# Freeing and summing gathered rows by half chunks in a four-layer graph network kernel

## The chip, the cores and the metric

One core of one Trainium2 chip. The metric is device time in microseconds (us) of one launch; lower is better.

## What is computed

Four graph layers run one after the other on 6,250 nodes of 256 features and 100,000 edges: graph attention with 8 heads, a SAGE block of two convolutions, a second attention block (8 heads of 64, then one head of 256), and an attention layer with 4 heads and self loops. Each takes the layer's result plus its input through a layer norm. Every layer has the same costly core, shown here for the first:

```python
s = leaky_relu(scores_src[src] + scores_trg[trg], 0.2)
exp_s = exp(s - max(s))
attn = exp_s / (segment_sum(exp_s, trg, N)[trg] + 1e-16)
out = segment_sum(proj[src] * attn[:, :, None], trg, N)
```

So for each edge a row of a table in HBM is gathered by the edge's source, scaled by a weight for each head, and added to its target's sum. The SAGE convolutions do the same without weights.

## The kernel before, in words

After a prologue that sorts the edges into tiles of 128 edges, the kernel runs `edge_phase` six times. They are called passes 1 to 6 here: attention with 8 heads (`mode="gat"`), two SAGE sums (`"sum"`), the block with 8 heads of 64 (`"neg"`, rows of 520 floats), its one-head layer (`"neg"`), and the last layer (`"shift"`). Passes 1, 2, 3 and 6 go over 208 chunks, passes 4 and 5 over 220. A chunk is `C = 4` tiles of 128 edges. A tile holds edges of one block of 128 target nodes in passes 1, 2, 3 and 6 (`G = 1`, so `GC = 4` sums in a chunk); in passes 4 and 5 two tiles share a block (`G = 2`, so `GC = 2` sums in a chunk).

All engines run the same loop over chunks, each in its own order, tied by semaphores:

- GpSimd (POOL in the profile) issues four indirect gathers for a chunk, one for a tile, into `rows[:, u % R]` (line 999). `R` buffers of a chunk each are there: 5 in passes 1, 2, 3 and 6, 4 in pass 4, 8 in pass 5. Before chunk n it waits until all sums of chunk n - R are done (line 994), and for the chunk's slots (line 996).
- VectorE (DVE) in its step n adds the sums of chunk n - 2 from PSUM into the accumulator (`add_sums`, line 1226) interleaved with the weighing of chunk n's tiles (`weigh`, line 1216, or 1214 for one head), then builds `turned` for chunk n + 2 (line 1185) and takes the scores of chunk n + 1 (`score_steps`, line 1198 first), for which it waits for that chunk's gathered rows. After each chunk it may do a piece of the node work of the batch before (the classes `Sage`, `Heads` and so on: projections, layer norms).
- TensorE (PE) in its step n does `sums(n - 1)`: for each tile one fp32 product of a one-hot matrix with the weighed rows (line 1112; the profile counts each as two matmuls), then `own_scores(n + 2)` (line 1091), which waits for `turned` of chunk n + 2, then a piece of node work.
- ScalarE (ACT) takes the exponentials (line 1025), builds one-hot matrices in some passes, and in pass 4 weighs the fourth tile of each chunk (line 1019).
- SyncE (SP) loads slots and node numbers ahead; its waits on `summed` (line 968) are not touched.

The order on each engine is the order in which the code of its block issues. In the passes with weights PE waits once for the whole chunk (`weighted`, line 1098, which DVE raises at line 1263 after its last tile), and `summed` rises by one with each of the chunk's `GC` sums (line 1115).

```python
if not below(n, R):
    pool.wait_ge(m.summed, g0 + GC * (n - R + 1))
pool.wait_ge(m.slots_in[u % S], in_slots(i, u))
pool.sem_inc(m.pool_passed, 1)
for j in range(C):
    pool.indirect_dma_start(...)
```

No engine waits for `pool_passed`.

Of the kernel before, what the change touches and what calls it, by code (L numbers as in the profile page):

```python
# [29 lines left out]
C = 4  # L30
# [44 lines left out]
class Tally:  # L75
# [26 lines left out]
    def next(self):  # L102
        self.n += 1
        return self.value + self.n
# [49 lines left out]
def below(n, limit):  # L154

    return isinstance(n, int) and n < limit
# [696 lines left out]
def edge_phase(nc, m, way, table, width, feat, heads, own, mode, then, ring=None, build=None, step=None):  # L853
# [7 lines left out]
    R, RO = ring or W.R, W.R  # L861
# [14 lines left out]
    with sc:  # L876
# [41 lines left out]
        def in_slots(i, u):  # L918
            return slots_at[u % S] + 16 * (U // S * i + u // S + 1)
# [22 lines left out]
        with nc.Block() as block:  # L942
# [44 lines left out]
            @block.gpsimd  # L987
            def _(pool):
                def body(i, count):
                    for u in range(count):  # L990
                        n = U * i + u
                        if not below(n, R):

                            pool.wait_ge(m.summed, g0 + GC * (n - R + 1))

                        pool.wait_ge(m.slots_in[u % S], in_slots(i, u))
                        pool.sem_inc(m.pool_passed, 1)
                        for j in range(C):
                            pool.indirect_dma_start(  # L999
                                rows[:, u % R, j, :], None, T,  # L1000
                                bass.IndirectOffsetOnAxis(ap=slots[:, u % S, j, 0:1], axis=0)).then_inc(m.gathered[u % R], 16)

                loop(pool, body)
                for u in range(CHUNKS - R, CHUNKS):
                    pool.wait_ge(m.gathered[u % R], gathered_at[u % R] + 16 * C * (u // R + 1))
                if node is not None:
                    node.end_pool(pool)
# [66 lines left out]
            @block.tensor  # L1074
            def _(pe):
                if node is not None:
                    node.engine["pe"] = pe
                regs = [pe.alloc_register(f"pe_block{q}_{table}") for q in range(GC * LC)] if weights else []

                def load_blocks(start):  # L1080
                    pe.reg_load(regs, m.block_of[way][0:1, bass.ds(start, GC * LC)])
                    return [pe.snap(r, min_val=0, max_val=NB - 1) for r in regs]

                def own_scores(n, u, blocks):
                    pe.wait_ge(m.turned_built, w0 + n + 1)
                    if not below(n, 2):

                        pe.wait_ge(m.scored, w0 + n - 1)
                    for j in range(C):
                        for k in range(3):  # L1090
                            last = pe.matmul(ps_own[u % 2][:, j * 8:j * 8 + own], turned[:, u % 2, j * P:(j + 1) * P],  # L1091
                                             own3[:, bass.ds(blocks[j // G], 1), k, :],
                                             start=(k == 0), stop=(k == 2))
                    last.then_inc(m.own_scored, 1)

                def sums(n, i, u):
                    if weights:
                        pe.wait_ge(m.weighted, w0 + n + 1)
                        if act_onehot:
                            pe.wait_ge(m.onehot_built, c0 + n + 1)  # L1100
                        if act_tiles:
                            pe.wait_ge(m.act_weighted, at["act_weighted"] + n + 1)
                    else:
                        pe.wait_ge(m.onehot_built, c0 + n + 1)
                        pe.wait_ge(m.gathered[u % R], in_rows(i, u))
                    for q in range(GC):
                        k = GC * n + q
                        if not below(k, SUMS):

                            pe.wait_ge(m.added, g0 + k - SUMS + 1)  # L1110
                        for j in range(G):
                            last = pe.matmul(ps_sum[(GC * u + q) % SUMS][:, 0:summed_cols], onehot[:, u % RO, G * q + j, :],  # L1112
                                             rows[:, u % R, G * q + j, 0:summed_cols],
                                             start=(j == 0), stop=(j == G - 1))
                        last.then_inc(m.summed, 1)

                if weights:
                    first_blocks = load_blocks(2 * GC)
                    own_scores(0, 0, first_blocks)
                    own_scores(1, 1, first_blocks[GC:])  # L1120
                if build is not None:
                    half.open_sums(pe)

                def body(i, count):
                    steps = slot_steps(i, node and node.pe, node and node.setup_pe)
                    for u in range(count):
                        n = U * i + u
                        if weights and u % LC == 0:
                            blocks = load_blocks(GC * n + 4 * GC)
                        next(steps, None)  # L1130
                        if u > 0:
                            sums(n - 1, i, u - 1)
                        elif not is_first(i):
                            sums(n - 1, i - 1, U - 1)
                        if weights and not (isinstance(n, int) and n + 2 >= CHUNKS):
                            own_scores(n + 2, u + 2, blocks[GC * (u % LC):])
                        if hooked(n):
                            half.take_columns(pe, n, u)
                        next(steps, None)
                    rest_of(steps)  # L1140

                loop(pe, body)
                sums(CHUNKS - 1, BATCHES - 1, W.LAST - 1)
                if build is not None:
                    half.close_sums(pe)
                if node is not None:
                    rest_of(node.pe(BATCHES - 1))
                if build is not None:
                    half.turn_nodes(pe)

            @block.vector
            def _(dve):
# [34 lines left out]
                def score_steps(n, i, u):  # L1187

                    found = ps_own[u % 2][:, 0:C * 8].rearrange("p (c h) -> p c h", h=8)
                    r, s = mine[:, u % 2, :, 0:heads], score[:, u % 2, :, 0:heads]  # L1190
                    dve.wait_ge(m.own_scored, w0 + n + 1)
                    dve.wait_ge(m.gathered[u % R], in_rows(i, u))
                    if mode == "neg" and not below(n, 2):

                        dve.wait_ge(m.weighted, w0 + n - 1)
                        if act_tiles:
                            dve.wait_ge(m.act_weighted, at["act_weighted"] + n - 1)
                    yield m.vec_step, step_of(dve.tensor_tensor(r, found[:, :, 0:heads], rows[:, u % R, :, feat:feat + heads], ALU.add))  # L1198
                    if mode == "shift":
                        yield m.vec_step, step_of(dve.scalar_tensor_tensor(r, r, SLOPE, r, ALU.mult, ALU.max))  # L1200
                        dve.tensor_tensor(s, r, found[:, :, heads:2 * heads], ALU.subtract).then_inc(m.scored, 1)
                        return
                    last = dve.scalar_tensor_tensor(s, r, SLOPE, r, ALU.mult, ALU.max)  # L1203
                    if mode == "gat":
                        yield m.vec_step, step_of(last)
                        best = m.score_max[:].rearrange("p (c h) -> p c h", h=8)
                        last = dve.tensor_tensor(best, best, s, ALU.max)  # L1207
                    last.then_inc(m.scored, 1)
# [37 lines left out]
                def body(i, count):  # L1246
                    steps.turn(i)
                    node_steps = slot_steps(i, node and node.dve, node and node.setup_dve)
                    for u in range(count):
# [7 lines left out]
                        if weights:  # L1257
                            next(adds, None)
                            dve.wait_ge(m.exped, w0 + n + 1)
                            for j in range(C - act_tiles):  # L1260
                                last = weigh(u, j)
                                next(adds, None)
                            last.then_inc(m.weighted, 1)
                            rest_of(adds)
                            if not last_two:
                                build_turned(n + 2, i, u + 2)
                            scores = iter(()) if last_one else score_steps(n + 1, i, u + 1)
                            done = next(scores, None)
                        else:
                            next(adds, None)  # L1270
# [1642 lines left out]
```

## Time and profile before

| what | us |
|---|---|
| median of 3 runs | 8205.78 (8199.59 to 8214.57) |
| the profiled execution | 8226.54 |
| its span, first to last instruction | 8224.1 |
| POOL busy | 5447.9 |
| PE busy (matmul) | 6113.0 |
| DVE busy | 5986.3 |

The page of the profile gives busy time by engine, groups of instructions by line, and waits. In a row of a group the numbers after the bar are busy us, mean ns of one, and the idle time of the engine just before them with what ended most of it. In a row of the timeline the first two numbers are start and length in us; the bracket is the idle time before it and what ended it. "issue" is idle time for which the profile shows no releaser. L999 is line 999.

### The profile page before, as it was taken

Reading aid. Unit: us, or ns where it says so; the run is one execution under the profiler, and the core shown is the slowest. Engines: PE = TensorE matmul, PEld = TensorE weight load, DVE = VectorE, ACT = ScalarE, POOL = GpSimd, SP = SyncE. Lnnn points to the kernel's source line nnn. Section 1 sums busy time; section 2 is a strip of 40 time slices with the busy share of each in tenths; the row PEclk is TensorE's granted clock in tenths of the full one; section 3 lists DMA queues with packets and bytes.
Section 4 is the critical chain, followed back from the end, with each engine's and each line's share of the span. In section 5 each row is a group of like instructions: output and inputs, shape, how many; then the busy total and the mean of one; then the engine's idle time right before and its main releaser. Section 6 shows DMA issues by size and latency. Waiting matters only on the chain. (4 is left out here: it accounts for less than half of the span.)

```text
span 8224.1 us, 145756 instructions
## 1 busy us (share of the span) xinstructions
PE 6113.0 (74%) x28965; PEld 3967.9 (48%) x28966; DVE 5986.3 (73%) x16638; ACT 3890.6 (47%) x10781; POOL 5447.9 (66%) x5385
## 2 busy tenths in 40 slices
PE   3685888884777876888885888888676776678886
PEld 2343555553555553555553344444455554455554
DVE  9996777766776775777775888788566665578887
ACT  1585444433665653555552444444344544344443
POOL 0576777770777775767772766677477776477775
PEclk6897777776999997999997989889777777677676
DMA  2002555562444444444454777678455557455555
GB/s 80 1 1 45 135 135 135 134 120 70 112 118 118 114 121 87 117 135 118 116 124 125 218 198 198 194 202 202 111 144 149 144 149 132 105 152 141 142 147 111
DMA packets 719731, 1048.56 MB, mean 127 GB/s; under 512 B 303180, under 2 KB 519756, under 8 KB 718924
## 3 DMA queue, kind: packets, MB, share of 16 engines
q0 software_dynamic: 281600, 792.78, 37.8%
q1 hardware_dynamic: 437324, 247.03, 11.8%
q8 instruction: 261, 4.28, 0.2%
q14 instruction: 546, 4.47, 0.2%
HBM read 969.66 MB, written 69.30 MB: 126 GB/s over the span
## 5 line engine op out<-in xcount | busy, mean ns | idle before, releaser
L999 POOL DMA_INDIRECT rows<-table,slots x5088 | 5064.8, 995 | 2250.2 <-issue 1483.6
L1112 PE MATMUL ps_sum<-rows,onehot 128*128 128x256 f32 (+3 forms) x10176 | 3669.2, 511 | 771.3 <-DVE acc L1226 309.5
L1112 PEld LDWEIGHTS ps_sum<-rows,onehot 128*128 128x128 f32 x10176 | 2216.6, 231 | 1702.7 <-issue 849.3
L1226 DVE TENSOR_TENSOR acc<-acc,ps_sum 128x256 f32 (+3 forms) x4208 | 1882.5, 447 | 929.6 <-PE ps_sum L1112 439.2
L1091 PE MATMUL ps_own<-sall,turned 128*128 x7776 | 579.1, 172 | 541.2 <-DVE turned L1185 534.5
L1091 PEld LDWEIGHTS ps_own<-sall,turned 128*128 128x128 bf16 x7776 | 473.9, 99 | 941.2 <-issue 839.6
L1039 ACT ACTIVATE apart<-iota_row,slots 128x128 f32<-128x128 f32 x2544 | 807.4, 388 | 7.6 <-issue 0.3
L1025 ACT ACTIVATE raw<-score 128x32 f32<-128x32 f32 (+1 forms) x440 | 96.6, 219 | 1336.0 <-DVE score L1203 1335.8
L285 PE MATMUL ps_part_half<-tiles_half,lanes_half 128*128 128x440 f16 x3200 | 700.4, 364 | 23.5 <-DVE tiles_half L165 21.7
L1216 DVE TENSOR_TENSOR rows<-rows 128x256 f32<-128x256 f32 x1664 | 697.2, 420 | 4.1 <-issue 3.4
L173 ACT ACTIVATE dist_half<-iota_row,neg_lane_by_src 128x128 f32<-128x128 f32 x1600 | 510.8, 390 | 399.9 <-PE ps_part_half L285 366.5
L177 ACT ACTIVATE lanes_half<-dist_half,code_by_src,neg_code_by_src 128x128 f32<-128x128 f32 x1600 | 659.0, 482 | 44.8
L1198 DVE TENSOR_TENSOR mine<-ps_own,rows 128x32 f32<-128x32 f32 (+2 forms) x856 | 149.4, 175 | 693.1 <-DMA rows<-table,slots 369.1
L165 DVE TENSOR_SCALAR tiles_half<-iota,tile_by_src 128x440 f16<-128x440 f16 x1600 | 508.9, 359 | 0.3
L285 PEld LDWEIGHTS ps_part_half<-tiles_half,lanes_half 128*128 128x128 f16 x3200 | 324.6, 102 | 326.2 <-issue 50.6
L1042 ACT ACTIVATE onehot<-apart,ones 128x512 f32<-128x512 f32 x636 | 459.1, 722 | 20.6
L1019 ACT ACTIVATE rows<-rows,raw 128x64 f32<-128x64 f32 x1760 | 443.4, 334 | 19.4 <-issue 15.1
L1168 DVE TENSOR_TENSOR onehot<-iota_row,slots 128x512 f32<-128x512 f32 x636 | 435.7, 685 | 21.6 <-PEq L942 13.3
L468 POOL DMA_INDIRECT scattered_by_dst<-acc x288 | 380.8, 1322 | 102.4 <-issue 102.4
L1216 DVE TENSOR_TENSOR rows<-rows,raw 128x512 f32<-128x512 f32 x660 | 435.7, 687 | 1.6 <-issue 1.3
L560 PE MATMUL sums_p<-tiles_p,lanes_p 128*128 128x416 f16 x2048 | 379.9, 341 | 60.3 <-DVE tiles_p L165 44.0
L1025 ACT ACTIVATE rows<-score,neg_bound 128x32 f32<-128x32 f32 x208 | 67.3, 324 | 602.7 <-DVE score_max L1207 602.7
(337 smaller groups left out, 5693.9 us busy)
## 6 DMA issues: line engine op xcount, KB each, us to landing
rows<-table,slots POOLq DMA_INDIRECT x5088
near<-nodes_by_src SPq DMA_DIRECT2D x440, 128.0 KB
near<-nodes_by_dst SPq DMA_DIRECT2D x416, 128.0 KB
acc<-table SPq DMA_DIRECT2D x147, 128.0 KB
slots<-slots_by_dst SPq DMA_DIRECT2D x832, 4.0 KB
table<-rows_sage_out SPq DMA_DIRECT2D x49, 260.0 KB
x<-acc SPq DMA_DIRECT2D x98, 128.0 KB
acc<-x SPq DMA_DIRECT2D x98, 128.0 KB
```

Source lines behind the costliest of these rows:

```text
L165: return dve.tensor_scalar(tiles, at_tile, edge.tile[:, bass.ds(col, 1)], None, ALU.is_equal)
L173: last = act.activation(dist[:, k, :], m.iota_row[:], ACT.Abs, bias=edge.neg_lane[:, bass.ds(col + k, 1)])
L177: last = act.activation(lanes[:, k, :], dist[:, k, :], ACT.Relu, bias=edge.code[:, bass.ds(col + k, 1)], scale=edge.neg_code[:, bass.ds(co ...
L285: last = pe.matmul(self.ps[part][:, 0:HALF[1]], part_of(self.lanes[:, u % 2, :, :], k, part), self.tiles[:, u % 2, k, :], start=False, sto ...
L999: pool.indirect_dma_start(rows[:, u % R, j, :], None, T, bass.IndirectOffsetOnAxis(ap=slots[:, u % S, j, 0:1], axis=0)).then_inc(m.gathere ...
L1019: last = act.activation(r, r, ACT.Copy, scale=raw[:, u % 2, j, h:h + 1])
L1039: last = act.activation(apart[:, j, :], m.iota_row[:], ACT.Abs, bias=nodes[:, u % S, j, 1:2], scale=-1.0)
L1042: act.activation(onehot[:, u % RO, :, :], apart[:], ACT.Relu, bias=m.ones[:, 0:1], scale=-1.0).then_inc(m.onehot_built, 1)
L1091: last = pe.matmul(ps_own[u % 2][:, j * 8:j * 8 + own], turned[:, u % 2, j * P:(j + 1) * P], own3[:, bass.ds(blocks[j // G], 1), k, :], st ...
L1112: last = pe.matmul(ps_sum[(GC * u + q) % SUMS][:, 0:summed_cols], onehot[:, u % RO, G * q + j, :], rows[:, u % R, G * q + j, 0:summed_cols ...
L1216: return dve.tensor_tensor(r, r, wide(w.rearrange("p (h w) -> p h w", w=1), [P, heads, hw]), ALU.mult)
L1226: dve.tensor_tensor(place, place, ps_sum[(GC * u + q) % SUMS][:, 0:summed_cols].rearrange("p (b w) -> p b w", b=1), ALU.add).then_inc(m.ad ...
```

## The change

GpSimd's wait on `summed` and the `pool_passed` increment move from before the chunk into the loop over its four tiles: before tiles 0 and 2, each time for the two tiles that are about to be overwritten. The wait for slots now stands ahead of them. `weighted` now counts by two for each chunk: VectorE raises it after tile 1 and after its last tile; TensorE waits for the first count before its first sum and for the second (and ScalarE's `act_weighted`, in pass 4) before the sum at `GC // 2`. VectorE's own wait on `weighted` is rewritten to the same moment as before.

```diff
-                        if not below(n, R):
-                            pool.wait_ge(m.summed, g0 + GC * (n - R + 1))
                         pool.wait_ge(m.slots_in[u % S], in_slots(i, u))
-                        pool.sem_inc(m.pool_passed, 1)
                         for j in range(C):
+                            if j % 2 == 0:
+                                if not below(n, R):
+                                    pool.wait_ge(m.summed, g0 + GC * (n - R) + (j + 2) // G)
+                                pool.sem_inc(m.pool_passed, 1)
                             pool.indirect_dma_start(
...
                     if weights:
-                        pe.wait_ge(m.weighted, w0 + n + 1)
                         if act_onehot:
                             pe.wait_ge(m.onehot_built, c0 + n + 1)
-                        if act_tiles:
-                            pe.wait_ge(m.act_weighted, at["act_weighted"] + n + 1)
...
                     for q in range(GC):
                         k = GC * n + q
+                        if weights and q == 0:
+                            pe.wait_ge(m.weighted, 2 * (w0 + n) + 1)
+                        if weights and q == GC // 2:
+                            pe.wait_ge(m.weighted, 2 * (w0 + n) + 2)
+                            if act_tiles:
+                                pe.wait_ge(m.act_weighted, at["act_weighted"] + n + 1)
...
-                        dve.wait_ge(m.weighted, w0 + n - 1)
+                        dve.wait_ge(m.weighted, 2 * (w0 + n - 1))
...
                             for j in range(C - act_tiles):
                                 last = weigh(u, j)
+                                if j in (C // 2 - 1, C - act_tiles - 1):
+                                    last.then_inc(m.weighted, 1)
                                 next(adds, None)
-                            last.then_inc(m.weighted, 1)
```

## Rows read from the trace of the kernel before

**Rows 1.** The page, busy time by engine: us, share of the span, instructions
```profile
PE 6113.0 (74%) x28965; PEld 3967.9 (48%) x28966; DVE 5986.3 (73%) x16638; ACT 3890.6 (47%) x10781; POOL 5447.9 (66%) x5385
```

**Rows 2.** Groups of instructions, the gathers, one row for each pass, 1 to 6
```profile
L999 POOL DMA_INDIRECT rows<-table,slots x832 | 807.9, 971 | 278.5 <-issue 233.4 <-POOLq L419 25.3 <-PE ps_sum L1112 19.8
L999 POOL DMA_INDIRECT rows<-table,slots x832 | 808.5, 972 | 447.0 <-issue 247.1 <-POOLq L1698 193.8 <-PE ps_sum L1112 6.1
L999 POOL DMA_INDIRECT rows<-table,slots x832 | 826.4, 993 | 383.0 <-issue 242.7 <-PE ps_sum L1112 70.5 <-POOLq L942 69.9
L999 POOL DMA_INDIRECT rows<-table,slots x880 | 943.2, 1072 | 511.7 <-issue 251.6 <-PE ps_sum L1112 146.4 <-POOLq L942 113.8
L999 POOL DMA_INDIRECT rows<-table,slots x880 | 853.1, 969 | 357.0 <-issue 273.1 <-POOLq L942 72.6 <-PE ps_sum L1112 10.4
L999 POOL DMA_INDIRECT rows<-table,slots x832 | 825.8, 993 | 273.0 <-issue 235.7 <-PE ps_sum L1112 29.0 <-POOLq L942 8.3
```

**Rows 3.** Timeline of POOL in pass 1, across the border of two chunks
```profile
905.37 0.94 POOL L999 DMA_INDIRECT rows<-table,slots  x1 [0.30 <-issue]
906.62 0.95 POOL L999 DMA_INDIRECT rows<-table,slots  x1 [0.30 <-PE ps_sum L1112]
907.87 0.95 POOL L999 DMA_INDIRECT rows<-table,slots  x1 [0.30 <-issue]
```

**Rows 4.** Timeline of POOL in pass 4, four of its late gathers
```profile
4468.71 1.42 POOL L999 DMA_INDIRECT rows<-table,slots  x1 [11.23 <-PE ps_sum L1112]
...
5233.39 1.42 POOL L999 DMA_INDIRECT rows<-table,slots  x1 [7.78 <-PE ps_sum L1112]
...
5340.75 1.42 POOL L999 DMA_INDIRECT rows<-table,slots  x1 [7.59 <-PE ps_sum L1112]
...
5768.61 0.94 POOL L999 DMA_INDIRECT rows<-table,slots  x1 [1.60 <-PE ps_sum L1112]
```

**Rows 5.** Timeline of pass 4, PE and POOL while node work runs
```profile
5545.56 3.60 PE L1112 MATMUL ps_sum<-rows,onehot 128*128 128x512 f32 x8
...
5549.31 1.99 PE L1980 MATMUL step_y_per_head<-w_per_head,xT_per_head 128*128 128x258 f32 x8
...
5550.00 1.41 POOL L999 DMA_INDIRECT rows<-table,slots  x1 [0.84 <-PE ps_sum L1112]
...
5551.13 0.60 PE L1965 MATMUL step_x_per_head<-ident,e_per_head 128*128 128x128 f32 x4
...
5551.57 3.60 PE L1112 MATMUL ps_sum<-rows,onehot 128*128 128x512 f32 x8
```

**Rows 6.** Timeline of DVE in pass 4, the score step after two late gathers
```profile
5242.33 0.19 DVE L1198 TENSOR_TENSOR mine<-ps_own,rows 128x32 f32<-128x32 f32 x1 [3.23 <-DMA rows<-table,slots]
...
5350.06 0.19 DVE L1198 TENSOR_TENSOR mine<-ps_own,rows 128x32 f32<-128x32 f32 x1 [1.78 <-DMA rows<-table,slots]
```

**Rows 7.** Waits of pass 4: us in total, times, longest us
```profile
PE ps_own L1091 <- DVE turned L1185: 183.3, 83, 20.1
...
DVE mine L1198 <- issue: 77.7, 54, 4.4
DVE mine L1198 <- DMA rows<-table,slots: 51.1, 43, 4.4
...
PE ps_sum L1112 <- ACT rows L1019: 19.9, 7, 6.7
```

**Rows 8.** The gathers of pass 3, who waited for them: us, times
```profile
  PE ps_sum L1112: 8.9, 3
```

**Rows 9.** Timeline of POOL in pass 6, three of five late gathers
```profile
7346.92 0.94 POOL L999 DMA_INDIRECT rows<-table,slots  x1 [1.69 <-PE ps_sum L1112]
...
7505.44 0.94 POOL L999 DMA_INDIRECT rows<-table,slots  x1 [3.35 <-PE ps_sum L1112]
...
7980.18 1.00 POOL L999 DMA_INDIRECT rows<-table,slots  x1 [1.87 <-PE ps_sum L1112]
```

**Rows 10.** Line 1226, its sequencer's register operations: ns min/median/max
```profile
L1226 DVEq FUSED_REGOPS  x4208: 57/57/71, 790.7 to 8182.4; - x192
```

## The prediction, made before the changed kernel was run

> **What bounds the kernel now.** I read the page's busy times first [rows 1]. No engine is full: PE 74%, DVE 73%, POOL 66%. These are averages over the prologue, six passes over the edges and the work between them, so I took the groups of instructions in the window of each pass (772 to 1834, 2052 to 3115, 3183 to 4324, 4437 to 5779, 5851 to 6989 and 7066 to 8158 us) and looked at the gathers, whose waits the change touches [rows 2]. In each row the idle time put down to "issue" is 230 to 275 us, about 0.30 us for each gather. The timeline shows why: in pass 1 a gather lasts 0.95 us and the next begins 0.30 us later, every time, at the border of two chunks as inside one [rows 3]. So gathers start 1.25 us apart, and 832 of them need 832 x 1.25 = 1040 us; the window of pass 1 has 1062. POOL sets passes 1, 2 and 5 alone. By the spans POOL would be free for 279 us of pass 1 [rows 2] and an earlier release might win some of it; by the spacing there is nothing to win.
>
> The Trainium skill (Perfetto Trace Analysis, section GPSIMD Engine Instruction) says the same of such spans: time them "by the start-to-start spacing of consecutive instructions". The trace agrees, with 1.25 us throughout pass 1.
>
> What is left is the time in which a gather starts later than 0.30 us after the one before. The column "PE ps_sum" holds it together with the ordinary gaps of 0.30 us: pass 1 has 19.8 us, pass 2 6.1 and pass 5 10.4, all ordinary, while pass 3 has 70.5, pass 4 146.4 and pass 6 29.0 [rows 2]. Taking off 0.30 us for each of the 69, 100 and 60 entries leaves about 50, 116 and 11 us. These 177 us are all that an earlier release can reach.
>
> **The change, part by part. GpSimd's wait, pass 4.** I went through the gather rows of the pass one by one: 59 first gathers of a chunk are late, from 4468.71 to 5768.61 us, for 123 us beyond the ordinary gap (a few are put down to "issue", hence more than the 116) (the first and the last of them are in [rows 4]). Such a gather starts 0.84 us after the last sum of chunk n - 4 ends (the sums end at 5545.56 + 3.60 = 5549.16, the gather starts at 5550.00) [rows 5]. Eight matmuls take 3.60 us, so the two last tiles, four matmuls, take about 1.72 us. After the change the chunk's first two gathers need only the first two tiles, so the first may start 1.72 us sooner; the third gather comes 2.5 us (two spacings) after it and by then the last sums are done, so the second wait is free. The gain for one late chunk is thus the smaller of 1.72 us and its lateness. Of the 59, 22 are late by more than 1.72 us, which makes 22 x 1.72 = 37.8, and the other 37 sum to 21.3 us: 59 us at most.
>
> Not all of it shortens the pass, as the rows must also be wanted sooner. DVE's first score step is what waits for them: after two of the long stalls it waits 3.23 and 1.78 us for the rows [rows 6], and in the whole pass 77.7 + 51.1 = 129 us [rows 7]. Cutting each of the 59 gains to DVE's wait in the same chunk leaves 41 us, read from the same rows. Half of this, 20.8 us, lies where node work runs in places 20 to 27 of a batch of 32 chunks. There PE is full: sums 3.60, product 1.99 and transposes 0.60 us fill the 6.01 us from 5545.56 to 5551.57 [rows 5], so one early start is worth something at the head of such a run and nothing in the chunks after it. The heads are about six of 1.72, 10 us, and I drop the rest, 11. Pass 4: 41 - 11 = 30 us.
>
> **Pass 6.** Five of its gathers are late by more than a microsecond (three of them are in [rows 9]): 1.39, 3.05, 1.69, 3.08 and 1.57 us beyond 0.30. Cut at 1.72 they make 8.1; the rest is small. DVE waits for rows here too, but less, so I take 6. **Pass 3.** The stalls there are 50 us, but PE, which takes the rows directly, waited for gathers only 8.9 us in three places [rows 8]: PE and DVE are behind, and POOL's stall is their shadow. Bounds 0 and 9, I take 2, nearer to nothing because most of the 50 us comes in runs of equal stalls of 0.6 us.
>
> **TensorE's half.** PE's queue has `own_scores(n + 2)` ahead of `sums(n)`, and that waits for `turned` of chunk n + 2, which DVE builds after it has weighed the last tile of chunk n. So when PE comes to the first sum, both halves are long weighed; PE's wait that counts is the one for `turned`, 183.3 us in pass 4 [rows 7]. Splitting `weighted` frees nothing except for the last two chunks of the four passes with weights, where no own scores follow, perhaps 0.5 us each. In pass 4 the wait for ScalarE's tile moves behind the first sum: PE waited for it seven times, 19.9 us [rows 7], most of it at the pass's start. Nothing to 5 us; together I take 2.
>
> **What is added.** On POOL one more wait and one more `sem_inc` a chunk, 1272 chunks. At the chunk's border the two waits and the `sem_inc` stand today, and the gap is 0.30 us as everywhere [rows 3]: they fit in the spacing, and so should the pair before tile 2. I count nothing. The ends of this cost: 0, and 0.057 us a chunk if it is not covered, the nearest duration of a lone sequencer operation [rows 10], 73 us in all. Queued behind the new wait are only the chunk's last two gathers, which waited for the same sums before. PE's and DVE's extra waits and increments run beside matmuls of 0.45 and vector operations of 0.4 us; same ends, no cost taken. SP's loads, and its wait on `summed`, stay as they are. The slots' wait, now first, has been met long before.
>
> **The sum:** 30 + 6 + 2 + 2 = 40 us. The profiled execution, 8226.5 us, would become 8186.5; it lies 0.25% over the median, and I take the 40 us off the median: 8205.8 - 40 = 8166 us.
>
> **The rivals.** *More than that.* Each stall is critical somewhere later in its batch: all 59 us of pass 4, 8 of pass 6, 9 of pass 3, and 4 for the rest, 80 us: 8126. For it: DVE's waits for rows in pass 4, 129 us, leave room. Against: the full PE of [rows 5].
>
> *Absorbed.* PE or DVE takes the earlier rows no earlier, as in pass 3; only one long stall in a batch tells, 7 x 1.72 = 12 us: 8194.
>
> *Contention.* Late gathers of pass 4 last 1.42 us where others take 0.94 [rows 3, 4], and its mean is 1072 ns against 971 in pass 1 [rows 2]: what runs on DVE at that moment lengthens them. Started sooner, they meet other DVE work. If the 59 lose another 0.47 us each, 28 us go: 8194 too; if they lose the 0.47 that they pay now, it is 28 us more gain, and 8138. A rule bears on this: the Trainium skill (SBUF — State Buffer, section Who interferes with whom) has a VectorE instruction with two SBUF inputs contend with a GpSimd instruction that reads SBUF. By that rule the weighing and adding of pass 4 are the cause, and they run wherever a gather is put, so that the mean would stay at 1072 ns and my sum with it.
>
> *Slower: the added pair costs.* Its place is the gap before the third gather of each chunk in passes 1, 2 and 5, where POOL is never waiting for anything and each nanosecond lengthens the pass. At 57 ns the 1272 chunks lose 73 us against 40 gained: 8206 + 33 = 8239. It decides from 40 / 1272 = 31 ns on. Against it stands the equal gap of [rows 3]; for it, that three instructions may fit where a fourth and a fifth in the same 5 us do not.
>
> *It doesn't do what it says:* this is so for the TensorE half, as worked out above, and costs the forecast nothing.
>
> **How the numbers follow.** Forecast, 8145 to 8185: 0.54. More: 0.20. Absorbed: 0.13. Contention against it: 0.06. Slower: 0.07. The first two are faster by over 0.2% (16 us, about what a measurement of this kernel can tell from no change), and a little of the absorbed case: 0.76. Within it: 0.17. Slower: 0.07. The range reaches from the rival with all stalls to the absorbed one and a little over, 8124 to 8197, and leaves out the slower one and the outer tails.
>
> **What would show each step.** Right: in pass 4 the gathers' idle time behind PE falls from 146 us to about 100, and stalls under 1.7 us are nearly gone; pass 4's window is about 30 us shorter, pass 6's about 6; passes 1, 2 and 5 keep their length within 2 us and the gap before every third gather is 0.30 us; PE's wait for `turned` stays. Wrong: a gap of 0.35 us or more before third gathers (slower); stalls gone but DVE's wait for rows in pass 4 hardly below 129 us less its share (absorbed); gathers of pass 4 with a mean over 1100 ns (contention); the third gather late in its turn, if the second half of a chunk's sums comes more than 2.5 us after the first.

## The result and the profile after

The changed kernel takes 8159.36 us (median of 4, 8151.11 to 8160.38) against 8207.77 us for the kernel before (median of 4): a ratio of 0.9938, with a 95% interval of 0.9926 to 0.9951. That is 48 us less, inside the predicted range and 8 us beyond the predicted 40.

The busy line of the page moves little. The profiled execution took 8159.5 us (span 8157.7).

```profile
PE 6049.8 (74%) x28965; PEld 3930.3 (48%) x28966; DVE 5977.0 (73%) x16638; ACT 3890.2 (48%) x10781; POOL 5472.3 (67%) x5385
```

The groups of the gathers answer to [rows 2], pass 1 to 6 again (L1112 is now L1115; lines up to 1091 kept their numbers):

```profile
L999 POOL DMA_INDIRECT rows<-table,slots x832 | 806.5, 969 | 278.7 <-issue 207.0 <-PE ps_sum L1115 46.3 <-POOLq L419 25.3
...
L999 POOL DMA_INDIRECT rows<-table,slots x832 | 808.5, 972 | 447.5 <-issue 210.9 <-POOLq L1702 194.2 <-PE ps_sum L1115 42.4
...
L999 POOL DMA_INDIRECT rows<-table,slots x832 | 828.2, 995 | 373.6 <-issue 208.8 <-PE ps_sum L1115 96.8 <-POOLq L942 68.0
...
L999 POOL DMA_INDIRECT rows<-table,slots x880 | 965.5, 1097 | 438.7 <-issue 256.4 <-POOLq L942 114.3 <-PE ps_sum L1115 67.9
...
L999 POOL DMA_INDIRECT rows<-table,slots x880 | 855.5, 972 | 358.3 <-issue 244.8 <-POOLq L942 73.6 <-PE ps_sum L1115 26.8
...
L999 POOL DMA_INDIRECT rows<-table,slots x832 | 825.7, 992 | 261.8 <-issue 207.5 <-PE ps_sum L1115 46.0 <-POOLq L942 8.3
```

Read the total of the idle time here and not its split. In pass 1 "PE ps_sum" went from 19.8 to 46.3 us and "issue" from 233.4 to 207.0, while the total stayed (278.5, 278.7): there are twice as many waits, and more ordinary gaps of 0.30 us are put down to them. The totals that moved are pass 3 (383.0 to 373.6), pass 4 (511.7 to 438.7) and pass 6 (273.0 to 261.8).

From the start of a pass's first gather to the end of its last, in us (from the gathers' records in the two traces):

| pass | before | after | measured | predicted |
|---|---|---|---|---|
| 1 | 1061.0 | 1059.9 | -1.1 | 0 |
| 2 | 1061.6 | 1061.8 | +0.2 | 0 |
| 3 | 1139.6 | 1133.7 | -5.9 | -2 |
| 4 | 1341.2 | 1289.9 | -51.3 | -30 |
| 5 | 1137.5 | 1140.2 | +2.7 | 0 |
| 6 | 1090.5 | 1079.3 | -11.2 | -6 |

The profiled executions differ by 67 us and the medians by 48. The profile of before lies 19 us over its median, that of after on it, so the table flatters the change by about that much; two runs below that still free whole chunks have 1335 us for pass 4.

In pass 4 the waits that answer to [rows 7] (us in total, times, longest):

```profile
PE ps_own L1091 <- DVE turned L1188: 166.1, 88, 20.3
...
DVE mine L1201 <- DMA rows<-table,slots: 42.1, 37, 3.3
...
DVE turned L1188 <- DMA near<-nodes_by_src: 26.4, 8, 5.9
...
PE ps_sum L1115 <- DVE acc L1229: 18.1, 5, 6.7
DVE mine L1201 <- issue: 17.5, 23, 2.0
```

Two of them before:

```profile
DVE turned L1185 <- DMA near<-nodes_by_src: 11.1, 6, 2.7
PE ps_sum L1112 <- DVE acc L1226: 7.0, 1, 7.0
```

DVE's wait for gathered rows fell from 128.8 to 59.6 us. PE's wait for `turned` hardly moved (183.3 before). Its wait for ScalarE's tile, 19.9 us before, is no longer listed, but those 19.9 us were not all won: the wait for VectorE's accumulation ahead of the same sums grew from 7.0 to 18.1 us, and the stall in the next section is put down to the one before (6.65 us) and to the other after (6.37 us).

One wait grew. VectorE waits for the node numbers `near`, from which it builds `turned`, for 26.4 us in place of 11.1. The two other kernels below that free whole chunks have 8.4 and 14.8 us, the second profile of the change 28.0. Most of it is five waits of 3.7 to 5.9 us, one in about 32 chunks. What it costs was not tested.

Gathers that start late fell from 59 chunks and 123 us to 25 chunks and 52 us; 12 of them are still over 1.72 us late.

The pass adds up on POOL alone. Leave out the entry of idle time before its first gather ("POOLq"): before, 397.9 us idle and 943.2 busy are 1341.1; after, 324.4 and 965.5 are 1289.9. Stalls fell by 73.5 us, and 22.3 us came back because the gathers themselves became longer, 1072 to 1097 ns.

### The profile page after: what moved, and what is told of

Same layout as the page of the kernel before. It is cut to its first block and busy times, and to the rows that moved or that the text cites. A ratio compares the mean times of both kernels' runs of the same rounds, so it can differ in the third digit from the quotient of the medians.

```text
span 8157.7 us, 149408 instructions
## 1 busy us (share of the span) xinstructions
PE 6049.8 (74%) x28965; PEld 3930.3 (48%) x28966; DVE 5977.0 (73%) x16638; ACT 3890.2 (48%) x10781; POOL 5472.3 (67%) x5385
## 5 line engine op out<-in xcount | busy, mean ns | idle before, releaser
L1115 PE MATMUL ps_sum<-rows,onehot 128*128 128x256 f32 (+3 forms) x10176 | 3588.7, 502 | 782.7 <-DVE acc L1229 327.7
L1115 PEld LDWEIGHTS ps_sum<-rows,onehot 128*128 128x128 f32 x10176 | 2174.6, 227 | 1685.8 <-issue 846.1
L1188 DVE TENSOR_SCALAR turned<-near,part_col 128x512 bf16<-128x512 bf16 x856 | 317.0, 370 | 54.6 <-DMA near<-nodes_by_src 52.4
```

## How much a long stall gave

The same chunk, before and after (timelines of PE and POOL, one line of each):

```profile
4826.34 6.46 PE L1112 MATMUL ps_sum<-rows,onehot 128*128 128x512 f32 x8 [6.65 <-ACT rows L1019]
...
4833.64 1.42 POOL L999 DMA_INDIRECT rows<-table,slots  x1 [7.97 <-PE ps_sum L1112]
```

```profile
4807.17 5.34 PE L1115 MATMUL ps_sum<-rows,onehot 128*128 128x512 f32 x8 [6.37 <-DVE acc L1229]
...
4811.61 1.45 POOL L999 DMA_INDIRECT rows<-table,slots  x1 [4.44 <-PE ps_sum L1115]
```

Before, the gather starts 7.30 us after the first sum does; after, 4.44 us: 2.86 us sooner, not 1.72. Only a part of this is the release by halves. The prediction took the last four matmuls at the speed of [rows 5], 3.60 us for eight. In the execution before, eight took 6.46 us here, and the last four of them, by their records, 2.69 us. In the changed kernel's execution eight took 5.34 us. Its gather starts 0.82 us after the fourth matmul ends (at 4810.79), and the eighth ends 1.72 us after the fourth. So the halves gave 1.72 us in this one, and the rest came from sums that were slow for a shorter time. The stretches 4820 to 4826, 4826 to 4833 and 4833 to 4840 us of the kernel before show why they were slow (PE, PEld, DVE, ACT and POOL busy, then the granted clock, DMA share and GB/s):

```profile
4820.00:4826.00 6.00, 0.00 (x0) 0.00 (x0) 0.18 (x1) 2.19 (x9) 4.44 (x5) 0.64 0.84 231
4826.00:4833.00 7.00, 6.66 (x21) 2.99 (x21) 5.32 (x12) 2.28 (x10) 0.00 (x0) 0.58 0.23 65
4833.00:4840.00 7.00, 7.00 (x32) 3.27 (x29) 6.34 (x13) 2.25 (x9) 5.15 (x5) 1.00 0.58 127
```

PE did nothing for the 6 us before. The sums that follow ran at a mean granted clock of 0.58, so mostly at the lower level of 1.2 GHz; only then was 2.4 GHz granted. Where rows come late PE idles, and where PE has idled the sums that follow are slow. In the kernel before, the last four matmuls ahead of the 22 long stalls took 1.72 us seven times and 1.92 to 2.99 us fifteen times. With each stall's own figure in place of 1.72, the ceiling of 59 us becomes 69 (67 in the profile of each of the two other kernels that free whole chunks). Over pass 4 the granted clock rose from 0.90 to 0.92.

## The experiments

Pass 4 is given from the first gather's start to the last one's end.

**GpSimd's halves alone**, `weighted` left whole:

```diff
                         for j in range(C):
+                            if j % 2 == 0:
+                                if not below(n, R):
+                                    pool.wait_ge(m.summed, g0 + GC * (n - R) + (j + 2) // G)
+                                pool.sem_inc(m.pool_passed, 1)
```

> Only GpSimd's wait by halves; TensorE, VectorE and `weighted` as before. Theory (the release is the whole gain, TensorE's half is worth nothing because its queue waits for turned first): the full 48 us or within 6 us of it, ratio 0.994, pass 4 some 50 us shorter in the trace. Rival (the halves of the weighing carry part of it, as the first two sums end sooner): under 35 us, ratio 0.9955 or more.

8169.09 us, ratio 0.9954 (0.9942 to 0.9967), pass 4 1304.9 us. These are 38 us, between the two expectations: less than "within 6 us of 48" and more than 35. GpSimd's release alone gives most of the gain. Its gathers in pass 4:

```profile
L999 POOL DMA_INDIRECT rows<-table,slots x880 | 970.8, 1103 | 444.5 <-issue 258.2 <-POOLq L942 110.4 <-PE ps_sum L1112 75.9
```

PE's wait for ScalarE's tile, one of the two things that the other half of the change could touch, is down without it:

```profile
PE ps_sum L1112 <- ACT rows L1019: 6.7, 5, 1.3
```

So 13 of its 19.9 us went without the wait being moved. It is 6.6 us in the profile of the added pair alone too, where nothing is released sooner: this wait differs by that much from profile to profile.

**TensorE's halves alone**, GpSimd's wait as before:

```diff
+                        if weights and q == 0:
+                            pe.wait_ge(m.weighted, 2 * (w0 + n) + 1)
+                        if weights and q == GC // 2:
+                            pe.wait_ge(m.weighted, 2 * (w0 + n) + 2)
```

> Only `weighted` by halves with TensorE's two waits; GpSimd as before. Theory: 0 to 5 us faster, ratio 0.9995 to 1.000, only from ScalarE's tile in pass 4 and the ends of passes. Rival (halves of the weighing matter by themselves): 10 us or more.

8203.47 us, 0.9995 (0.9986 to 1.0004), pass 4 1334.8 us: by itself nothing that shows, as expected.

**The added pair alone.** The second wait and increment are there, both waits for the chunk's full count:

```diff
                             if j % 2 == 0:
                                 if not below(n, R):
-                                    pool.wait_ge(m.summed, g0 + GC * (n - R) + (j + 2) // G)
+                                    pool.wait_ge(m.summed, g0 + GC * (n - R + 1))
                                 pool.sem_inc(m.pool_passed, 1)
```

> The kernel before with a second wait and increment on GpSimd before tile 2, both for the same full count as before tile 0, so that nothing is released sooner. Theory (the pair fits in the spacing of 1.25 us): no change, ratio 0.999 to 1.001, and gaps of 0.30 us before every third gather. Rival (it costs, and the change won more than its net 48 us): 57 ns on 1272 chunks, 73 us slower, ratio 1.009; at 5 ns a gather in the saturated passes still 1272 x 4 x 0.003 = 15 us, 1.002.

8209.23 us, 1.0004 (0.9996 to 1.0013). POOL in pass 1, where it waits for nothing:

```profile
906.29 0.95 POOL L999 DMA_INDIRECT rows<-table,slots  x1 [0.30 <-issue]
907.54 0.95 POOL L999 DMA_INDIRECT rows<-table,slots  x1 [0.30 <-issue]
908.79 0.95 POOL L999 DMA_INDIRECT rows<-table,slots  x1 [0.30 <-issue]
910.05 0.95 POOL L999 DMA_INDIRECT rows<-table,slots  x1 [0.30 <-issue]
911.30 0.95 POOL L999 DMA_INDIRECT rows<-table,slots  x1 [0.31 <-PE ps_sum L1112]
```

Four gathers in a row hold one of each position in a chunk, and none has a longer gap. 73 us were the price in the slower rival; the interval allows 11 at most. The rival's reason holds for passes 1, 2 and 5 alone, 636 chunks and 36 us at 57 ns, and that is excluded as well.

**The change once more**, beside these three on one chip.

> The changed kernel as it is, beside the three parts on the same chip. Theory and rival alike: 0.994 of before; the release alone should equal it within 0.1% if TensorE's half is worth nothing.

8162.33 us, 0.9948 (0.9935 to 0.9961), pass 4 1287.3 us. The release alone is 0.08% above it, within the 0.1% that "TensorE's half is worth nothing" allowed; the intervals of the two overlap widely.

**ScalarE's wait by itself.** Two kernels: GpSimd's halves with that one wait moved behind the first sum in pass 4 (`act_late`), and the whole change with that wait left ahead of the first sum (`act_first`).

```diff
                     for q in range(GC):
                         k = GC * n + q
+                        if act_tiles and q == GC // 2:
+                            pe.wait_ge(m.act_weighted, at["act_weighted"] + n + 1)
```

> GpSimd's release by halves, `weighted` whole, and in pass 4 TensorE's wait for ScalarE's tile moved before the second sum. Theory (what TensorE's half gave in pass 4 is the wait for ScalarE alone, which finishes after VectorE): pass 4 as short as in the whole change, 1287 to 1292 us from the first gather to the last. Rival (it is the half count of VectorE's weighing): 1303 to 1307 us, as with the release alone.

8168.98 us, 0.9952 (0.9938 to 0.9965), pass 4 1298.7 us.

```diff
                         if weights and q == GC // 2:
                             pe.wait_ge(m.weighted, 2 * (w0 + n) + 2)
-                            if act_tiles:
-                                pe.wait_ge(m.act_weighted, at["act_weighted"] + n + 1)
```

> The whole change, but in pass 4 TensorE waits for ScalarE's tile before the first sum, as in the kernel before. Theory (ScalarE's wait is what counts): pass 4 back at 1303 to 1307 us. Rival (VectorE's half count): it stays at 1287 to 1292.

8164.07 us, 0.9944 (0.993 to 0.9957), pass 4 1296.4 us. Both lie between the kernels that they were to separate. By the order of PE's queue `act_first` does what GpSimd's halves alone do, except in the last two chunks of a pass, and yet its pass 4 is 8.5 us shorter in the profile. POOL's idle time is the same in the two (335.3 and 334.1 us); what differs is how long the gathers lasted (961.1 and 970.8 us). One profile of a pass doesn't resolve less than that.

**A finer release.** GpSimd waits before every tile where a tile has a sum of its own (passes 1, 2, 3 and 6):

```diff
-                            if j % 2 == 0:
+                            if j % G == 0:
                                 if not below(n, R):
-                                    pool.wait_ge(m.summed, g0 + GC * (n - R) + (j + 2) // G)
+                                    pool.wait_ge(m.summed, g0 + GC * (n - R) + (j + G) // G)
```

> The whole change, with GpSimd's wait before every tile in passes 1, 2, 3 and 6 (tile j for j + 1 sums); passes 4 and 5, where two tiles share a sum, as in the change. Theory (only what is still late can be won, and passes 1, 2 and 6 have nothing late left while pass 3's stalls shadow TensorE): within 0.1% of the changed kernel. Rival (a finer release pays again as the half did, or its two more waits cost): 10 us or more faster or slower.

8158.95 us, 0.9937 (0.9924 to 0.9951): no more than the change. In its profile pass 3 took 1141.9 us, against 1133.7 and 1135.8 with the change, and passes 1, 2 and 6 were as long as with the change. So halves gave all that a finer release does.

**What lengthens a gather.** Two programs of their own, which leave out all of the reference's work: GpSimd issues 40 gathers in each of several stretches while VectorE repeats one operation. In the first the shapes had 512 columns.

```python
pool.indirect_dma_start(rows[:, n % R, :], None, x, ...)
dve.tensor_tensor(c[:, k % 4, :], a[:], b[:], ALU.mult)    # two operands in SBUF
dve.tensor_tensor(acc[:, k % 4, :], a[:], ps[:], ALU.add)  # one in PSUM
```

> A kernel by itself that leaves out all of the reference's work: seven times 40 gathers of 128 rows of 1 KB on GpSimd while VectorE runs 76 equal operations of 512 columns: none; a product of two SBUF tiles; a sum of an SBUF and a PSUM tile; a bf16 compare with a column; an fp32 product of a PSUM tile with a column; two SBUF tiles again; none. Theory (a gather is held up by a VectorE instruction that reads two SBUF tiles and by no other of these): spans of about 0.95 us in all stretches but the second and sixth, 1.2 us or more there. Rival (any VectorE work, or the fast bf16 form, holds it up): 1.1 us or more in the third, fourth or fifth stretch.

The expectation failed: every stretch had 946 ns. Two of its stretches, the product first and the sum from PSUM second:

```profile
L74 POOL DMA_INDIRECT rows<-in_x,idx x79 | 74.7, 946 | 28.8 <-issue 23.5 <-DVE col L90 5.4
...
L50 DVE TENSOR_TENSOR c<-a,b 128x512 f32<-128x512 f32 x76 | 47.6, 702 | 0.0
...
L53 DVE TENSOR_TENSOR acc<-a,ps 128x512 f32<-128x512 f32 x76 | 45.5, 678 | 0.0
```

But a product took 47.6 / 76 = 0.626 us, half the 1.25 us between two gathers. Every gather met the products at the same moment of theirs. One moment was tried 40 times, and that it happened to be harmless says nothing on the others. So the second program varies the width:

```python
kinds = ((None, 0), (two_in(384), 116), (two_in(640), 76), (weighing, 92),
         (two_in(1024), 48), (from_psum, 120), (one_in, 120), (two_in(800), 60))
```

> The first kernel of this kind showed gathers of 946 ns beside every kind of VectorE work, but its product ran at 0.626 us each, half the gathers' 1.25 us, so both may have kept step. Again it leaves out all of the reference's work: eight times 40 gathers beside none; products of two SBUF tiles of 384, of 640 columns; the weighing's form, in place with a broadcast column, 512; a product of two SBUF tiles of 1024; a sum with a PSUM tile, 384; an fp32 product of one SBUF tile with a column, 512; two SBUF tiles of 800. Theory (a gather that starts while VectorE reads two SBUF tiles waits for it, and the step hid it): means of 1.05 us or more in the second to fifth and the eighth stretch, 0.95 beside none and PSUM. Rival (two SBUF inputs don't matter, only the broadcast operand of the weighing and the one-hot matrix does): 0.95 everywhere but the fourth. Third (none of it by itself): 0.95 everywhere.

Groups of its stretches, in each VectorE's operation and the gathers beside it: products of 384, 640, 800 and 1024 columns, the weighing's form, the sum from PSUM, and a fp32 `tensor_scalar` with one SBUF operand:

```profile
L45 DVE TENSOR_TENSOR c<-a,b 128x384 f32<-128x384 f32 x116 | 54.5, 542 | 0.0
L70 POOL DMA_INDIRECT rows<-in_x,idx x40 | 44.0, 1101 | 14.6 <-issue 11.9 <-DVE col L86 2.7
...
L45 DVE TENSOR_TENSOR c<-a,b 128x640 f32<-128x640 f32 x76 | 56.0, 813 | 0.0
L70 POOL DMA_INDIRECT rows<-in_x,idx x40 | 46.1, 1152 | 14.6 <-issue 11.9 <-DVE col L86 2.7
...
L45 DVE TENSOR_TENSOR c<-a,b 128x800 f32<-128x800 f32 x60 | 54.2, 977 | 0.0
L70 POOL DMA_INDIRECT rows<-in_x,idx x40 | 54.2, 1354 | 14.7 <-issue 11.9 <-DVE col L86 2.8
...
L70 POOL DMA_INDIRECT rows<-in_x,idx x40 | 62.2, 1554 | 19.3 <-issue 11.9 <-DVE col L86 7.4
L45 DVE TENSOR_TENSOR c<-a,b 128x1024 f32<-128x1024 f32 x48 | 54.6, 1218 | 0.0
...
L49 DVE TENSOR_TENSOR c<-c,col 128x512 f32<-128x512 f32 x92 | 57.3, 698 | 0.0
L70 POOL DMA_INDIRECT rows<-in_x,idx x40 | 37.8, 946 | 14.7 <-issue 11.9 <-DVE col L86 2.8
...
L52 DVE TENSOR_TENSOR acc<-a,ps 128x384 f32<-128x384 f32 x110 | 51.2, 538 | 0.0
L70 POOL DMA_INDIRECT rows<-in_x,idx x40 | 37.8, 945 | 14.7 <-issue 11.9 <-DVE col L86 2.8
...
L70 POOL DMA_INDIRECT rows<-in_x,idx x40 | 83.1, 2077 | 17.9 <-issue 11.9 <-DVE col L86 6.0
L55 DVE TENSOR_SCALAR c<-a,col 128x512 f32<-128x512 f32 x120 | 47.6, 481 | 0.0
```

Products with both operands in SBUF lengthen the gathers, from 946 to 1101, 1152, 1354 and 1554 ns as they get wider. The sum that reads PSUM leaves them at 945, and at 384 columns it keeps no step with them (51.2 / 110 = 0.465 us). The weighing's form, from which 1.05 us or more was expected too, shows nothing, but it kept step (57.3 / 92 = 0.623 us) and is not acquitted by this: in the kernel before, gathers of pass 4 that started while VectorE weighed took 1168 ns in the mean (252 of them), and those that started beside the accumulation from PSUM or beside no VectorE work 945 (207 and 186). The Trainium skill (SBUF — State Buffer, section Who interferes with whom) has it so: two SBUF inputs contend with a GpSimd instruction that reads SBUF, at most one outside certain fast modes does not. By that rule, the traces agree for products and for the sum from PSUM.

**`turned` between the halves.** The wait that is left in PE's queue ahead of the sums is the one for `turned`, so VectorE builds it after tile 1 instead of after the last tile:

```diff
+                                if j == C // 2 - 1 and not last_two:
+                                    build_turned(n + 2, i, u + 2)
                                 next(adds, None)
                             rest_of(adds)
-                            if not last_two:
-                                build_turned(n + 2, i, u + 2)
```

> The whole change, and VectorE builds `turned` of chunk n + 2 after tile 1 of chunk n in place of after its last tile, so that TensorE's queue reaches the first sum while the second half is still being weighed. Theory (the queue's order is why the halves of the weighing gave so little): pass 4 shorter by 5 to 20 us than with the change, up to 0.25% in all, passes 1, 2, 3, 5 the same as GpSimd sets them or TensorE is behind. Rival (pass 4 waits for work that is behind for other reasons): within 3 us in pass 4, ratio to before 0.994 as the change.

8158.55 us, pass 4 1293.0 us. The theory failed where it was placed: pass 4 is no shorter than with the change (1289.9 and 1287.3), and PE's wait for `turned` there is 172.6 us. The ratio, 0.9907 (0.9891 to 0.9922), looks like a gain, but the kernel before was at 8234.45 us in this set of runs (8226.28 to 8242.81, nine runs) and near 8207 in all others. In microseconds this kernel is where the change is. What raised the kernel before is not known. If it raised every kernel of that set, this one gained some 25 us; if it raised that kernel alone, nothing.

The trace shows a gain that nobody expected, in other passes. Pass 1 took 1053.1 us and pass 6 1075.7, and with both extensions together (below) 1054.1 and 1073.6; in the seven other profiles with GpSimd's waits inside the chunk pass 1 took 1056.0 to 1059.9 and pass 6 1079.3 to 1084.0. In pass 1 the gathers are shorter, 961 and 963 ns in the mean against 965 to 969; in pass 6 they are about 984 ns in both against 992 to 997. That is some 4 and 7 us, by one profile of each kernel.

**Eight increments more.** Nine stand where the change has one, ahead of tile 2:

```diff
-                                pool.sem_inc(m.pool_passed, 1)
+                                for _ in range(1 if j == 0 else 9):
+                                    pool.sem_inc(m.pool_passed, 1)
```

> The whole change with nine increments of `pool_passed` before tile 2 in place of one, eight more sequencer instructions a chunk, 10176 in all. Theory (a few fit in the 1.25 us spacing because the gather before is still being written): gaps before third gathers stay 0.30 us and the ratio stays 0.994 if eight cost less than about 0.95 us together; at 57 ns each they make 0.46 us and are hidden. Rival (each added increment lengthens the spacing): 8 x 0.057 x 1272 = 580 us slower; at 5 ns each 50 us.

8183.79 us, 0.9934 (0.992 to 0.9947) in the same set of runs. POOL in pass 1:

```profile
910.53 0.95 POOL L1000 DMA_INDIRECT rows<-table,slots  x1 [0.30 <-PE ps_sum L1116]
911.78 0.94 POOL L1000 DMA_INDIRECT rows<-table,slots  x1 [0.30 <-issue]
913.03 0.95 POOL L1000 DMA_INDIRECT rows<-table,slots  x1 [0.30 <-PE ps_sum L1116]
914.29 0.94 POOL L1000 DMA_INDIRECT rows<-table,slots  x1 [0.30 <-issue]
```

The gap ahead of the third gather of a chunk holds a wait and nine increments and is 0.30 us; passes 1 and 2, which POOL alone sets, took 1056.1 and 1061.2 us, no longer than before. At 57 ns each the eight would have been 416 x 8 x 0.057 = 190 us in these two passes. Where POOL does wait, they cost. The third gather of the same chunk of pass 3, with nine increments and then with the change's one:

```profile
3606.20 0.70 PE L1116 MATMUL ps_sum<-rows,onehot 128*128 128x256 f32 x2 [3.74 <-DVE acc L1230]
...
3608.33 0.95 POOL L1000 DMA_INDIRECT rows<-table,slots  x1 [2.10 <-issue]
```

```profile
3608.47 0.72 PE L1115 MATMUL ps_sum<-rows,onehot 128*128 128x256 f32 x2 [3.73 <-DVE acc L1229]
...
3610.00 1.05 POOL L999 DMA_INDIRECT rows<-table,slots  x1 [1.47 <-PE ps_sum L1115]
```

The gather starts 1.43 us after the sum that it waits for, in place of 0.81. In pass 3, 15 of its 16 late third gathers have 1.44 to 1.46 us, and all 16 in the two profiles of the change have 0.81 or 0.82. So eight increments that stand behind a wait which ends late cost 0.63 us, 79 ns each. There are 16 such gathers in pass 3 and 9 in pass 4 here, late by 18.6 and 4.1 us, against 7 and none, 7.6 us, in the first profile of the change. Against the kernel with `turned` between the halves, measured beside it, the whole is 25 us slower; how much of this is the increments was not separated.

**Both extensions together**, a wait before every tile and `turned` after tile 1 (their diffs are shown above):

> Both extensions of the change together: `turned` built after tile 1, and GpSimd's wait before every tile in passes 1, 2, 3 and 6. By itself the early `turned` came to 0.9907 of the kernel before, in a call in which that kernel took 8234 us, and the by-tile wait to 0.9937, the change being 0.994. Theory (the early `turned` gains some 25 us more and the by-tile wait nothing): 0.990 to 0.992. Rival (the 0.9907 is of that call's level, as the trace's passes are as long as with the change): 0.993 to 0.995.

8145.7 us (six runs, 8136.49 to 8159.37), 0.9924 (0.9912 to 0.9937), pass 4 1288.5 us. The ratio falls between theory and rival. It is the fastest kernel measured here, but its interval overlaps both of the change's (0.9926 to 0.9951, 0.9935 to 0.9961), and the two edits one by one gave nothing clear in time. That it beats the change is likely, by its shorter passes 1 and 6, and not shown.

## Where the prediction was right and where not

**Pass 4's term, 30 us, was too small.** With three profiles of kernels that free whole chunks and two of the change, POOL's pass 4 reads (us; idle time without the entry before the first gather):

| kernel | idle | busy | mean gather, ns |
|---|---|---|---|
| before | 397.9 | 943.2 | 1072 |
| TensorE's halves alone | 378.8 | 956.0 | 1086 |
| added pair alone | 383.3 | 951.3 | 1081 |
| GpSimd's halves alone | 334.1 | 970.8 | 1103 |
| the change | 324.4 | 965.5 | 1097 |
| the change again | 324.7 | 962.6 | 1094 |

The mean of the first three is 386.7 idle and 950.2 busy, that of the last two 324.6 and 964.1: 62 us of stall gone, 14 given back in longer gathers, 48 net. A finer release leaves pass 4 as it is in the change, and took 1287.9 us there.

Three steps were mis-sized. The largest are the two cuts from 59 to 30 us, to DVE's wait for rows and for a full PE: 62 us of stall went, and nearly nothing had to be cut. DVE's wait for rows fell by 69 us, more than the 59 that were allowed for all stalls; it is 129 to 146 us in the three profiles that free whole chunks and 60 to 75 in the two of the change. The second is the 1.72 us for the last two tiles, which was read from a steady stretch: by each stall's own matmuls the ceiling is 67 to 69 us and not 59, and the 62 fit under it. The third is the 14 us that longer gathers took back, which the sum put at nothing. That POOL also carries time won in one chunk into the next is possible, but the numbers do not need it and nothing here shows it.

So the total came out nearer than its parts. Pass 4 gave twice the stall that was forecast and returned a quarter of it. That 40 us is only 8 off is in part luck.

**Contention** was a rival that read "instead of the gain"; it came beside the gain. The statement that the mean would stay at 1072 ns missed: it is 1097 and 1094, or some 16 ns over the mean of the three kernels that free whole chunks. The mechanism that it was built on, two-operand work on VectorE, is shown for plain products by `contention2`, and not for the adding, which was counted in: that has one operand in PSUM, and gathers that started beside it took 945 ns. Why the mean rose is shown in part. The step in doubt is that such work "runs wherever a gather is put". Beside the weighing it nearly held: 252, 276 and 265 gathers started there in the three kernels that free whole chunks, at 1168, 1186 and 1182 ns, and 275 and 267 in the two profiles of the change, at 1190 and 1196. Beside VectorE's node work more do, 101 and 106 where it was 86 to 88, and what these last beyond 946 ns grew from 34 to 36 us to 41.

**Passes 6 and 3** were mis-sized in the same direction, 11 and 6 us for 6 and 2. All five late gathers of pass 6 are gone, also the two at 3.05 and 3.08 us that were cut at 1.72. Seven third gathers of pass 3 are now late, 7.6 us in all, which answers to "the third gather late in its turn", in the pass where POOL's stall is the shadow of PE and DVE; in pass 4 there is none.

**TensorE's half, 2 us**, is not settled. Alone nothing shows (0.9995). On top of GpSimd's halves the two sets of runs of the change stand at 0.9948 and 0.9938 against 0.9954, with intervals that overlap. In pass 4 the three profiles with the change's code (the finer release is one) read 1287.3 to 1289.9 us, and the three that have GpSimd's halves and less than the whole of TensorE's 1296.4 to 1304.9. That speaks for it. Against it, the kernel with nine increments has TensorE's half too and took 1305.2, kernels that do the same on PE's queue lie 8.5 us apart, and `act_late` and `act_first` did not isolate it. It is worth between nothing and about 13 us (0.9954 less 0.9938). That PE's wait for `turned` would stay was right, 183.3 to 166.1 us.

**The added pair at 0** held: the slower rival is refuted by `pair_only`, and by `many_incs` for eight increments more in the passes where it was placed. The reason is narrower than the prediction had it: added increments cost nothing ahead of a gather that waits for nothing, and 79 ns each ahead of one whose wait ends late. **Passes 1, 2 and 5** kept their length within 3 us, pass 5 just over the 2 that were given. "1.25 us throughout" is not quite so: the mean gather of pass 1 lasts 971 ns, 25 more than one beside no other work, and over 832 gathers this is the 21 us between the 1040 of the prediction and the pass. The **absorbed** case fell by [rows 7] against the waits above. **More than that** had the reason right, as DVE's waits for rows left the room, but its 80 us lie far beyond the 48 measured.

## What to carry to other kernels

What a release in parts wins is set by how long the consumer takes for the last part. Read it from the rows of the stalls themselves and not from steady ones: here TensorE had just idled and ran at the lower clock, and the last part took up to 2.99 us in place of 1.72. A cut for what other engines may absorb wants as much evidence as the gain itself; here the cuts were the largest error. On an engine whose instructions start at a fixed spacing, look at that spacing before costing added waits and increments; here they vanished in it where the engine waited for nothing, and did not where it waited. In a test of contention, check that the two sides' periods have no simple ratio, or it samples one phase only.

## What the runs showed of the hardware that was not expected

Back-to-back fp32 `tensor_scalar` operations with a single SBUF operand can shut a gather out until they end; it was seen once. Of the two gathers that started beside them, the first lasted 1.16 us and the second 46 us (timeline of POOL in `contention2`):

```profile
371.93 46.01 POOL L70 DMA_INDIRECT rows<-in_x,idx  x1 [0.30 <-issue]
```

The 120 operations in that stretch were busy for 47.6 us, until 417.82, and the gather ended at 417.94. The other 38 started when VectorE had nothing left to do, so the mean of 2077 ns above is the work of one gather. This is far from what one operation of 481 ns could hold, and unlike the two-operand products, beside which the longest gathers took about 2 us. The Trainium skill (SBUF — State Buffer, section Who interferes with whom) names `tensor_scalar` among those that can enter a mode taking the shared ports; no run here shows which mode it ran in. The main kernel has such operations a few at a time between others, and nothing like it shows: in pass 5 before, 173 gathers started beside the one-head weighing, a fp32 `tensor_scalar` too, and took 967 ns in the mean and 1.09 us at most.
